# Target keys written to DRAM while counting and loaded back for the weighted keys of the last stage

## The chip, the cores and the metric

One Trainium2 chip, and one of its cores. The metric is the time of one execution on the device, in microseconds (us), as the median of several runs. The core has five engines that run at the same time and wait for each other through semaphores: TensorE (PE, matrix products), VectorE (DVE), ScalarE (ACT), GpSimd (POOL) and SyncE (SP, which in this kernel only issues transfers between DRAM and the on-chip memory, SBUF). TensorE writes its results to PSUM, which DVE and ACT read.

## The reference

A graph with 3125 nodes of 128 features and 100000 edges, sorted by target node. Two attention layers and one plain graph convolution:

```python
for l in range(2):                                   # attention layers
    out_self = x @ Ws[l] + bs[l]
    neigh = x[row] @ Wn[l] + bn[l]                   # row = src, col = dst of each edge
    logits = x[col] @ Wa[l, :D] + neigh @ Wa[l, D:] + ba[l]
    score = sigmoid(logits)[:, None]
    agg = segment_sum(neigh * score, col)
    ssum = segment_sum(score, col)
    x = layer_norm(gelu(out_self + agg / (ssum + 1e-06)) + x, gamma[l], beta[l])
x = layernorm(x0 + x)
h = x @ kernel                                       # last layer
out = segment_sum(edge_weight[:, None] * h[src], dst)
x = layernorm(x + relu(out + bias))
```

## The kernel before

No edge is gathered one by one. The kernel builds dense tables from one-hot vectors. Edges are sorted by target, so a window of two target nodes holds at most 128 edges; 25 windows make a group, and 63 groups cover the 3125 nodes. For each group DVE builds two one-hot arrays from the edges' numbers with `onehot_of` (L986): the source one-hot `HI`, 128 x 3200 bf16, from the source's quotient, and the target key `KEY`, 128 x 1250 bf16, from the source's remainder and the target's place in its window. A product of the two on PE gives, for each window, how often each source node sends an edge to each target. Both arrays have two slots, so group G uses slot G % 2.

The order of the work:

- *Counting.* `count_onehots_on` builds HI and KEY of each group on DVE, `count_group_on` multiplies them on PE (L557), ACT copies the counts to an 8-bit table `C` (L769). 14 groups are done ahead (`first_groups`; `READY[0] + LEAD` is 14); the rest is interleaved with the steps of the first attention layer (`steps_loop`, with two groups in every four steps).
- *Two attention passes* (l = 0, 1). Per step ACT computes 625 scores for 125 sources (L783), DVE multiplies them with the counts (L1041), PE adds the product with the features to the sums (L574). The buffers of the scores are `score_bufs`, and a part of `nb`.
- *Between.* SP writes the features x1 to a DRAM table (L436), waits for that, and reloads them in another layout into `ab` (L438); they are needed at the very end. PE multiplies the features with the last kernel (L694), DVE clears the sums (L1242).
- *The last stage.* For each of the 63 groups DVE builds KEY and HI anew and multiplies KEY with three parts of the edge weights into `KW`, 128 x 3750 bf16 (`last_onehots`, L1066). PE multiplies HI with KW (L593), ACT copies the result (L802). Five groups make a column of 250 targets; a column's products with the features (turned by L602, copied by L809, multiplied by L614, added by DVE in L1077) run interleaved with the groups of the next column. `columns_loop` runs columns 0 and 1, then a loop over pairs of columns, then the rest; the order inside a column is written out in `column_items`. Column 0 has no such products beside it.
- *The end.* The sums are turned back, the last norm is taken, and SP writes the output.

What holds the order together in the last stage: DVE starts group G when PE has finished group G - 2 (`C_bank`), PE starts group G when KW of G is there (`C_hot`). Instructions of one engine run in the order of the program, so a wait holds up all that is behind it. SP issues its transfers in this manner too. `fast` is a value computed from the data: it is 1 when every edge was caught in a window, as here, and otherwise a general path runs that this document doesn't touch.

Of the kernel before, what the change touches and what calls it, by code (L numbers as in the profile page):

```python
# [10 lines left out]
BF16 = mybir.dt.bfloat16  # L11
# [17 lines left out]
def gnn_kernel(nc, x, src, dst, edge_weight, Ws, bs, Wn, bn, Wa, ba, gamma, beta, kernel1, bias1, out):  # L29
    N, D = x.shape  # L30
    E = src.shape[0]
    L = Ws.shape[0]
    P = 125
    T = N // P
# [26 lines left out]
    with ExitStack() as ctx:  # L61
        def sb(name, shape, dt=F32):
            return ctx.enter_context(nc.sbuf_tensor(name, shape, dt))

        def sem(name):
            return ctx.enter_context(nc.semaphore(name))
# [47 lines left out]
        KEY = hot[:, 2 * GW * HV:].rearrange("q (s w v) -> q s w v", s=2, v=KEYS)  # L114
        hotf = hot[:].bitcast(F32)
        x_in = hotf[0:P, 0:T * D].rearrange("p (t d) -> p t d", d=D)
        score_bufs = sb("score_bufs", [P, 3 * JC])
        S = [score_bufs[:, j * JC:(j + 1) * JC] for j in range(2)]
        PR = [score_bufs[:, 2 * JC:3 * JC], nb[0:P, T * NW:T * NW + JC]]

        flat = arena[:]

# [53 lines left out]
        h_table = nc.dram_tensor("h_table", [N, D], F32).ap()  # L178
        a_table = nc.dram_tensor("a_table", [N, 1], F32).ap()
        x1_table = nc.dram_tensor("x1_table", [N, D], F32).ap()  # L180
        blocks = nc.dram_tensor("edge_blocks", [LASTB + 1, 3 * SLOTS], I32).ap()


# [43 lines left out]
        B_mm = [sem(f"attention_steps_done{l}") for l in range(L)]  # L227
        B_ev = [sem(f"sums_copied{l}") for l in range(L)]
        C_hot = sem("W_onehots_ready")
        C_key = sem("W_keys_ready")  # L230
        C_bank = sem("W_banks_ready")
        C_ev = sem("W_banks_copied")
        C_t = sem("W_transposes_ready")
# [159 lines left out]

        FREE_A, FREE_AEV = 4, 3
        FREE_B = 2
        FREE_C, FREE_CEV, FREE_T, FREE_TEV, FREE_O, FREE_ADD = 4, 3, 14, 2, 7, 7

        NBU = -(-T // 3)
# [19 lines left out]
        @block.sync  # L418
        def _(sp):
            sp.dma_start(samp_i, dst.rearrange("(p b e) -> p b e", b=T, e=BLOCK)).then_inc(samp_in, 16)  # L420

            for f, a in enumerate((src, dst, edge_weight.bitcast(I32))):
                over = bass.AP(a.tensor, 0, [[BLOCK, LASTB + 1], [1, SLOTS]])
                sp.dma_start(blocks[:, f * SLOTS:(f + 1) * SLOTS], over).then_inc(blocks_out, 16)

            fast = is_fast(sp)
            for l in range(PASSES):
                with sp.If(fast == 0):
                    general_loads(sp, l)
                if l == L - 1:  # L430

                    sp.wait_ge(pre_gelu, l * T // JT)
                    sp.dma_start(x_in, x.rearrange(tiles, p=P)).then_inc(x0_in, 16)

                    sp.wait_ge(new_x, L * T // JT)
                    sp.dma_start(x1_table.rearrange(tiles, p=P), xs[:]).then_inc(x1_out, 16)  # L436
                    sp.wait_ge(x1_out, 16)
                    sp.dma_start(tmp, x1_table.rearrange(hl, t=T)).then_inc(x1_in, 16)  # L438
            for q in range(BANKFULS):
                t = span(q)  # L440
                sp.wait_ge(fin_ok, q + 1)
                sp.dma_start(out.rearrange(hl, t=T)[:, t.start:t.stop, :], so[:, t.start:t.stop, :]).then_inc(out_ok, 16)
            sp.wait_ge(out_ok, 16 * BANKFULS)
            sp.wait_ge(blocks_out, 48)

        def use_of(l, j, second):
            return USES[l][2 * j + second] if l == L - 1 else USES[l][j]
# [543 lines left out]
        def count_onehots_on(dve):  # L991
            def group(G, slot, part):
                if part == 0:

                    dve.wait_ge(A_bank, G * 3 + 1)
                    onehot_of(HI[:, slot], 0, G, HV)
                    return
                onehot_of(KEY[:, slot], 1, G, KEYS).then_inc(A_hot, 1)

            return group  # L1000
# [55 lines left out]
        def last_onehots(dve):  # L1056
            dve.sem_inc(C_add, FREE_ADD)

            def build(G, slot):

                dve.wait_ge(C_bank, G * 3 + 1)
                onehot_of(KEY[:, slot], 1, G, KEYS).then_inc(C_key, 1)
                onehot_of(HI[:, slot], 0, G, HV)
                dve.wait_ge(C_key, G + 1)
                at = wpairs[:, G * GW:(G + 1) * GW] if isinstance(G, int) else wpairs[:, bass.ds(G * GW, GW)]
                nc.vector.tensor_tensor(KW[:, slot].rearrange("q w j (v u) -> q w j v u", u=2),  # L1066
                                        KEY[:, slot].rearrange("q w (v u) -> q w v u", u=2).unsqueeze(2).to_broadcast([128, GW, 3, KEYS // 2, 2]),
                                        at.unsqueeze(3).to_broadcast([128, GW, 3, KEYS // 2, 2]),
                                        ALU.mult).then_inc(C_hot, 1)

# [8 lines left out]
            def column(s, par, ng, behind):  # L1079

                for g in range(ng):
                    build(s * 5 + g, (par + g) % 2)
                    if g and behind:
                        for q in products_in(ng, g - 1):
                            add(s - 1, q)
                    if g == 0 and behind == 2:
                        for q in products_in(5, 4):
                            add(s - 2, q)
# [57 lines left out]
        def _(dve):  # L1146
# [79 lines left out]
            dve.wait_ge(reps, 1)  # L1226

            count_onehots = count_onehots_on(dve)
            first_groups(dve, count_onehots, MIX["vector"], LEAD)
            dve.wait_ge(et_sb, 10)  # L1230

# [61 lines left out]
```

## Time and profile before

| | us |
|---|---|
| median of 3 runs | 1113.99 (1113.21 to 1114.71) |
| the profiled execution | 1111.37 |
| its span, first to last instruction | 1109.6 |
| PE busy | 842.9 (76%) |
| DVE busy | 863.6 (78%) |
| ACT busy | 542.9 (49%) |
| POOL busy | 160.2 (14%) |
| DMA | 18.15 MB moved |

The busy times are sums over the whole span, in which stages with different limits follow one another; which engine sets the pace has to be read stage by stage. In the rows below, PEld is TensorE's load of weights, which overlaps the matmuls, and SPq is SyncE's queue of transfers. "x50" is a count of instructions that were put together. The bracket at the end of a line of the timeline says how long the engine had idled before and what released it.

### The profile page before, as it was taken

The page shows a single profiled execution, that of the slowest core. Times are in us where ns is not written, and L with a number is a line of the kernel's source. Part 1 is how long each engine was busy: PE and PEld are TensorE (multiplying, and loading weights), DVE is VectorE, ACT ScalarE, POOL GpSimd, SP SyncE. Part 2 cuts the span into 40 slices and gives each one's busy share as a digit, 9 for nine tenths or more (in the row PEclk, how much of TensorE's full clock was granted, in tenths as well). Part 3 has the DMA queues.
Part 4 walks back from the last instruction along what each step waited for, and adds up shares of the span by engine and source line. Part 5 has one row for each costly group of instructions (what it writes and reads, how often), then busy time and mean ns, then how long its engine had stood idle before and what let it go on. Part 6 is the DMA issues. An engine that isn't in the chain of part 4 may idle for free.

```text
span 1109.6 us, 27514 instructions
## 1 busy us (share of the span) xinstructions
PE 842.9 (76%) x10371; PEld 720.2 (65%) x10371; DVE 863.6 (78%) x1100; ACT 542.9 (49%) x898; POOL 160.2 (14%) x107
## 2 busy tenths in 40 slices
PE   6472478777777787888678773589989898989990
PEld 3462477667676776788677673477767776777760
DVE  5145989998999865465775766799989798989947
ACT  0137567656657462456545451255545454555530
POOL 0142000130402221001542542000000000000002
PEclk9685579889889898998998996789999899999995
DMA  6320000000000001000000000200000000000001
GB/s 205 90 79 0 1 1 1 1 1 1 1 1 1 1 0 59 1 0 1 0 0 1 0 1 22 96 2 3 2 3 2 3 2 3 2 3 2 2 2 58
DMA packets 24871, 18.15 MB, mean 16 GB/s; under 512 B 2302, under 2 KB 23254, under 8 KB 24649
## 3 DMA queue, kind: packets, MB, share of 16 engines
q1 hardware_dynamic: 16838, 11.60, 3.4%
q10 hardware_dynamic: 5856, 2.64, 0.9%
q0 software_dynamic: 2080, 2.51, 0.8%
q8 instruction: 74, 1.21, 0.4%
q14 instruction: 23, 0.19, 0.1%
HBM read 13.53 MB, written 8.00 MB: 19 GB/s over the span
## 4 chain that ended last, share of the span: by engine, by line
PE 30%; DVE 15%; issue 10%; ACT 2%; POOL 1%; DVEq 1%; ACTq 0%; POOLq 0%
PE ps L574 11%; PE ps L614 8%; PE ps L593 6%; PE ps L602 4%; DVE nb L1066 4%; DVE hot L986 2%; DVE score_bufs L1041 2%; DVE nb L1041 1%; DVE stats L927 1%; DVE xa L1077 1%; PE ps L694 1%; DVE mv L930 1%; DVE so L937 0%; ACT L783 0%; POOL rstd L458 0%
## 5 line engine op out<-in xcount | busy, mean ns | idle before, releaser
L986 DVE TENSOR_TENSOR hot<-edge_pairs,iota 128x3200 bf16<-128x3200 bf16 (+1 forms) x254 | 331.5, 1351 | 35.0 <-PE ps L593 18.9
L783 ACT ACTIVATE score_bufs<-ab,nb 125x625 f32<-125x625 f32 x250 | 198.8, 817 | 194.3 <-DVE nb L1041 97.9
L574 PE MATMUL ps<-nb,score_bufs 125*125 (+1 forms) x1260 | 182.4, 296 | 29.9 <-DVE score_bufs L1041 28.8
L574 PE MATMUL ps<-nb 125*125 (+1 forms) x1240 | 178.7, 295 | 27.6 <-DVE nb L1041 26.2
L574 PEld LDWEIGHTS ps<-nb,score_bufs 125*125 125x125 f32 x1260 | 164.2, 205 | 38.1 <-issue 30.3
L574 PEld LDWEIGHTS ps<-nb 125*125 125x125 f32 x1240 | 160.7, 204 | 36.6 <-issue 35.9
L593 PE MATMUL ps<-nb,hot 128*128 128x50 bf16 x4725 | 141.2, 187 | 32.0 <-DVE nb L1066 19.5
L593 PEld LDWEIGHTS ps<-nb,hot 128*128 128x128 bf16 x4725 | 138.4, 98 | 41.0 <-issue 23.2
L1041 DVE TENSOR_TENSOR score_bufs<-score_bufs,arena 125x625 f32<-125x625 f32 x126 | 119.9, 952 | 53.5 <-PE ps L574 29.4
L1041 DVE TENSOR_TENSOR nb<-score_bufs,arena 125x625 f32<-125x625 f32 x124 | 116.5, 940 | 45.6 <-PE ps L574 29.5
L802 ACT COPY arena<-ps 125x450 f32<-125x450 f32 x189 | 96.9, 513 | 103.9 <-PE ps L593 99.8
L614 PE MATMUL ps<-arena,hcur 125*128 125x500 f32 (+1 forms) x350 | 146.2, 544 | 0.2 <-ACT arena L809 0.2
L1066 DVE TENSOR_TENSOR nb<-hot,weight_pairs 128x3750 bf16<-128x3750 bf16 x63 | 132.6, 2104 | 0.0
L809 ACT COPY arena<-ps 125x500 f32<-125x500 f32 (+1 forms) x175 | 86.3, 534 | 89.0 <-PE ps L602 86.8
L557 PE MATMUL ps<-hot 128*128 128x50 bf16 x1600 | 60.6, 194 | 81.4 <-DVE hot L986 75.3
L557 PEld LDWEIGHTS ps<-hot 128*128 128x128 bf16 x1600 | 53.4, 103 | 91.9 <-ACT arena L769 47.7
L458 POOL TENSOR_TENSOR rstd<-veps,minus_half 125x5 f32<-125x5 f32 x22 | 26.3, 1197 | 546.7 <-DVE veps L932 546.7
L602 PEld LDWEIGHTS ps<-ident,arena 125*125 125x125 f32 x625 | 84.4, 197 | 30.2 <-issue 25.2
L602 PE MATMUL ps<-ident,arena 125*125 125x125 f32 x625 | 93.1, 288 | 3.4 <-ACT arena L809 2.8
L769 ACT CAST arena<-ps 125x450 f32 (+1 forms) x189 | 83.6, 516 | 16.7 <-PE ps L557 16.6
L614 PEld LDWEIGHTS ps<-arena,hcur 125*128 125x128 f32 x350 | 58.6, 191 | 39.6 <-issue 38.5
L1077 DVE TENSOR_TENSOR xa<-xa,ps 128x500 f32<-128x500 f32 (+1 forms) x91 | 53.9, 614 | 22.5 <-PE ps L614 22.5
(108 smaller groups left out, 544.7 us busy)
## 6 DMA issues: line engine op xcount, KB each, us to landing
xs<-in_x_dram ACTq DMA_DIRECT2D x1, 1562.5 KB
hot<-in_x_dram SPq DMA_DIRECT2D x1, 1562.5 KB
x_table<-xs SPq DMA_DIRECT2D x1, 1562.5 KB
ab<-x_table SPq DMA_DIRECT2D x1, 1562.5 KB
edge_blocks<-in_src_dram SPq DMA_DIRECT2D x1, 1561.0 KB
edge_blocks<-in_dst_dram SPq DMA_DIRECT2D x1, 1561.0 KB
edge_blocks<-in_edge_weight_dram SPq DMA_DIRECT2D x1, 1561.0 KB
out_dram<-so SPq DMA_DIRECT2D x6, 250.0 KB
```

What stands on the lines that cost most here:

```text
L557: last = pe.matmul(ps[:, 4 + i, (w - w0) * KEYS:(w - w0 + 1) * KEYS], HI[:, slot, w, :], KEY[:, slot, w, :], start=True, stop=True)
L574: last = pe.matmul(ps[0:P, 2 * (j % 2) + k // 3, (k % 3) * (D + 1):(k % 3 + 1) * (D + 1)], PR[slot][:, k * P:(k + 1) * P], nb_row(r, 0, D ...
L593: last = pe.matmul(ps[:, i, (w - w0) * KEYS:(w - w0 + 1) * KEYS], HI[:, slot, w, :], KW[:, slot, w, j, :], start=(j == 0), stop=(j == 2))
L602: last = pe.transpose(ps[0:P, bank, (r % PER_BANK) * P:(r % PER_BANK + 1) * P], W[par][:, r, k * P:(k + 1) * P], ident[0:P, 0:P])
L614: last = pe.matmul(ps[:, 5 + q % 3, 0:n], hcur[:, par, k, :], WT[k][:, q * PER_BANK:q * PER_BANK + len(span(q)), :].rearrange("p r c -> p ...
L769: nc.scalar.copy(C[:, :, bass.ds(G * GC + WIN * w0, n)] if not isinstance(G, int) else C[:, :, G * GC + WIN * w0:G * GC + WIN * w0 + n], p ...
L783: nc.scalar.activation(S[slot], ab[:, j * JC:(j + 1) * JC], ACT.Sigmoid, bias=nb_row(r, B, B + 1)).then_inc(B_s[l], 1)
L802: nc.scalar.copy(W[par][:, :, c0:c0 + n], ps[0:P, i, 0:n * T].rearrange("p (c r) -> p r c", r=T)).then_inc(C_ev, 1)
L809: nc.scalar.copy(WT[k][:, q * PER_BANK:q * PER_BANK + m, :], ps[0:P, bank, 0:m * P].rearrange("p (r c) -> p r c", c=P)).then_inc(C_tev, 1)
L986: return nc.vector.tensor_tensor(to.rearrange("q w (v u) -> q w v u", u=2), at.rearrange("q (w u) -> q w u", u=2).unsqueeze(2).to_broadcas ...
L1041: nc.vector.tensor_tensor(PR[slot], S[slot], c, ALU.mult).then_inc(B_p[l], 1)
L1066: nc.vector.tensor_tensor(KW[:, slot].rearrange("q w j (v u) -> q w j v u", u=2), KEY[:, slot].rearrange("q w (v u) -> q w v u", u=2).unsq ...
```

## The change

In the counting stage SP writes each group's KEY to a DRAM table, 320 KB a group, after DVE has built it. DVE waits, before it builds a key, until the key two groups earlier has been written. At the end of the counting SP loads the keys of groups 0 and 1 back into the two slots of KEY. In the last stage DVE builds no keys: five buffers (`SAVED`: the two slots of KEY, and three parts of `score_bufs`, which is widened from 125 to 128 partitions for it) take the loaded keys in turn, and the product of L1066 reads them. Groups 2, 3 and 4 are loaded when the second attention pass is over; from group 5 on each load waits until the group five back has been weighted. In SP's program these loads stand behind the write and the reload of x1.

```diff
-        score_bufs = sb("score_bufs", [P, 3 * JC])
+        score_bufs = sb("score_bufs", [128, 3 * JC])
...
+        saved_bufs = score_bufs[:].bitcast(BF16).rearrange("q (s n) -> q s n", s=3)
+        SAVED = [KEY[:, 0], KEY[:, 1]] + [saved_bufs[:, i].rearrange("q (w v) -> q w v", v=KEYS) for i in range(3)]
...
+        key_table = nc.dram_tensor("key_table", [GROUPS, 128, GW * KEYS], BF16).ap()
...
-        C_key = sem("W_keys_ready")
+        key_out = [sem(f"keys_saved{i}") for i in range(2)]
+        key_in = [sem(f"keys_loaded{g}") for g in range(5)]
...
+        FREE_KEY = 16
...
+            def save_keys(G):
+                sp.wait_ge(A_hot, G + 1)
+                sp.dma_start(key_table[G], KEY[:, G % 2].rearrange("q w v -> q (w v)")).then_inc(key_out[G % 2], 16)
+
+            def load_keys(G):
+                sp.dma_start(SAVED[G % 5].rearrange("q w v -> q (w v)"), key_table[G]).then_inc(key_in[G % 5], 16)
+
+            for G in range(READY[0] + LEAD):
+                save_keys(G)
+
             fast = is_fast(sp)
             for l in range(PASSES):
                 with sp.If(fast == 0):
                     general_loads(sp, l)
+                if l == 0:
+                    with sp.If(fast == 1):
+                        for G in range(READY[0] + LEAD, GROUPS):
+                            save_keys(G)
+
+                        for i in range(2):
+                            sp.wait_ge(key_out[i], FREE_KEY + 16 * ((GROUPS + 1 - i) // 2))
+                        sp.wait_ge(A_bank, 3 * (GROUPS + LEAD) + FREE_A)
+
+                        load_keys(0)
+                        load_keys(1)
+                if l == L:
+                    with sp.If(fast == 1):
+                        for G in range(2, GROUPS):
+                            if G < 5:
+
+                                sp.wait_ge(B_mm[L - 1], T * NJ + FREE_B)
+                            else:
+                                sp.wait_ge(C_hot, G - 4)
+                            load_keys(G)
                 if l == L - 1:
...
+
+                dve.wait_ge(key_out[slot], G * 8 + (FREE_KEY - 8 * slot))
                 onehot_of(KEY[:, slot], 1, G, KEYS).then_inc(A_hot, 1)
...
-            def build(G, slot):
+            def build(G, slot, s, g):
 
                 dve.wait_ge(C_bank, G * 3 + 1)
-                onehot_of(KEY[:, slot], 1, G, KEYS).then_inc(C_key, 1)
                 onehot_of(HI[:, slot], 0, G, HV)
-                dve.wait_ge(C_key, G + 1)
+                dve.wait_ge(key_in[g], s * 16 + 16)
                 at = wpairs[:, G * GW:(G + 1) * GW] if isinstance(G, int) else wpairs[:, bass.ds(G * GW, GW)]
                 nc.vector.tensor_tensor(KW[:, slot].rearrange("q w j (v u) -> q w j v u", u=2),
-                                        KEY[:, slot].rearrange("q w (v u) -> q w v u", u=2).unsqueeze(2).to_broadcast([128, GW, 3, KEYS // 2, 2]),
+                                        SAVED[g].rearrange("q w (v u) -> q w v u", u=2).unsqueeze(2).to_broadcast([128, GW, 3, KEYS // 2, 2]),
...
+            for i in range(2):
+                dve.sem_inc(key_out[i], FREE_KEY)
             first_groups(dve, count_onehots, MIX["vector"], LEAD)
```

## Rows read from the trace of the kernel before

**Rows 1.** Windows by stage: busy us per engine, PEclk, DMA share, GB/s.
```profile
107.00:142.00 35.00, 16.01 (x329) 14.31 (x330) 34.51 (x29) 17.62 (x40) 0.00 (x0) 0.50 0.00 1
142.00:333.00 191.00, 143.71 (x1825) 135.72 (x1823) 180.61 (x199) 121.71 (x212) 28.67 (x15) 0.89 0.00 1
...
702.00:729.00 27.00, 14.70 (x375) 14.08 (x375) 26.75 (x19) 7.92 (x16) 0.00 (x0) 0.64 0.17 65
729.00:1079.00 350.00, 329.78 (x5326) 255.23 (x5326) 307.79 (x263) 177.20 (x361) 0.00 (x0) 0.98 0.01 2
```

**Rows 2.** DVE by shape, 729 to 1079 us: count, busy us, mean ns, idle.
```profile
L1066 DVE TENSOR_TENSOR nb<-hot,weight_pairs 128x3750 bf16<-128x3750 bf16 x58 | 122.0, 2104 | 0.0
L986 DVE TENSOR_TENSOR hot<-edge_pairs,iota 128x3200 bf16<-128x3200 bf16 x57 | 103.6, 1818 | 0.0
...
L986 DVE TENSOR_TENSOR hot<-edge_pairs,iota 128x1250 bf16<-128x1250 bf16 x57 | 46.0, 807 | 19.6 <-PE ps L593 18.9
```

**Rows 3.** PE's waits, 729 to 1079 us: total us, times, longest.
```profile
PE ps L593 <- issue: 12.5, 4, 3.3
PE ps L593 <- DVE nb L1066: 4.2, 7, 1.2
```

**Rows 4.** Timeline, two columns' starts: start us, us, engine, line, [idle before].
```profile
844.75 2.10 DVE L1066 TENSOR_TENSOR nb<-hot,weight_pairs 128x3750 bf16<-128x3750 bf16 x1
...
846.99 1.47 PE L593 MATMUL ps<-nb,hot 128*128 128x50 bf16 x51 [0.50 <-DVE nb L1066]
...
872.59 2.31 PE L593 MATMUL ps<-nb,hot 128*128 128x50 bf16 x51 [3.07 <-issue]
```

**Rows 5.** Timeline, 702 to 731 us: first groups of the last stage.
```profile
702.39 2.55 DVE L986 TENSOR_TENSOR hot<-edge_pairs,iota 128x1250 bf16<-128x1250 bf16 x2 [0.25 <-DVE xa L1242]
704.06 0.27 SPq L438 DMA_DIRECT2D ab<-x_table  x1
704.85 2.10 DVE L1066 TENSOR_TENSOR nb<-hot,weight_pairs 128x3750 bf16<-128x3750 bf16 x1
...
713.80 2.11 DVE L1066 TENSOR_TENSOR nb<-hot,weight_pairs 128x3750 bf16<-128x3750 bf16 x1
...
727.23 2.11 DVE L1066 TENSOR_TENSOR nb<-hot,weight_pairs 128x3750 bf16<-128x3750 bf16 x1
...
729.39 1.48 PE L593 MATMUL ps<-nb,hot 128*128 128x50 bf16 x51 [1.17 <-DVE nb L1066]
```

**Rows 6.** Timeline of SyncE's queue: issue, us held, line, transfer.
```profile
11.68 10.48 SPq L424 DMA_DIRECT2D edge_blocks<-in_edge_weight_dram  x1
424.97 0.33 SPq L433 DMA_DIRECT2D hot<-in_x_dram  x1
687.18 0.27 SPq L436 DMA_DIRECT2D x_table<-xs  x1
```

**Rows 7.** Windows at the start and around the x1 copy, as group 1.
```profile
5.00:10.00 5.00, 2.14 (x7) 0.87 (x8) 3.12 (x8) 0.00 (x0) 0.00 (x0) 1.00 0.91 281
...
696.00:699.00 3.00, 2.19 (x21) 2.00 (x19) 0.00 (x0) 2.07 (x5) 0.00 (x0) 1.00 0.36 109
...
714.00:717.00 3.00, 1.77 (x60) 1.67 (x57) 3.00 (x3) 0.96 (x3) 0.00 (x0) 0.91 0.30 128
717.00:720.00 3.00, 1.06 (x42) 0.94 (x37) 3.00 (x2) 1.40 (x3) 0.00 (x0) 1.00 0.07 23
```

**Rows 8.** DMA queues, 687 to 704.06 us: packets, MB, share.
```profile
q1 hardware_dynamic: 3130, 1.60, 31.3%
```

**Rows 9.** DVE by shape, 107 to 142 us, as group 2.
```profile
L986 DVE TENSOR_TENSOR hot<-edge_pairs,iota 128x3200 bf16<-128x3200 bf16 x14 | 25.5, 1819 | 12.6 <-PEq L738 12.6
L986 DVE TENSOR_TENSOR hot<-edge_pairs,iota 128x1250 bf16<-128x1250 bf16 x14 | 11.3, 804 | 0.0
```

**Rows 10.** DVE's timeline in the mixed counting stage.
```profile
269.15 2.54 DVE L986 TENSOR_TENSOR hot<-edge_pairs,iota 128x3200 bf16<-128x3200 bf16 x2
...
273.05 2.54 DVE L986 TENSOR_TENSOR hot<-edge_pairs,iota 128x3200 bf16<-128x3200 bf16 x2
```

More of the change, by code:

```diff
@@ L116, in gnn_kernel @@
         x_in = hotf[0:P, 0:T * D].rearrange("p (t d) -> p t d", d=D)
-        score_bufs = sb("score_bufs", [P, 3 * JC])
-        S = [score_bufs[:, j * JC:(j + 1) * JC] for j in range(2)]
-        PR = [score_bufs[:, 2 * JC:3 * JC], nb[0:P, T * NW:T * NW + JC]]
+        score_bufs = sb("score_bufs", [128, 3 * JC])
+        S = [score_bufs[0:P, j * JC:(j + 1) * JC] for j in range(2)]
+        PR = [score_bufs[0:P, 2 * JC:3 * JC], nb[0:P, T * NW:T * NW + JC]]
+        saved_bufs = score_bufs[:].bitcast(BF16).rearrange("q (s n) -> q s n", s=3)
+        SAVED = [KEY[:, 0], KEY[:, 1]] + [saved_bufs[:, i].rearrange("q (w v) -> q w v", v=KEYS) for i in range(3)]
         flat = arena[:]
@@ L444, in _ @@
             sp.wait_ge(blocks_out, 48)
+            for i in range(2):
+                sp.wait_ge(key_out[i], FREE_KEY + 16 * ((READY[0] + LEAD + 1 - i) // 2))
         def use_of(l, j, second):
@@ L1081, in column @@
                 for g in range(ng):
-                    build(s * 5 + g, (par + g) % 2)
+                    build(s * 5 + g, (par + g) % 2, s, g)
                     if g and behind:
@@ L1228, in _ @@
             count_onehots = count_onehots_on(dve)
+            for i in range(2):
+                dve.sem_inc(key_out[i], FREE_KEY)
             first_groups(dve, count_onehots, MIX["vector"], LEAD)
```

## The prediction

> **What bounds the kernel now.** I read the table of stretches first. The counting stage opens with a stretch in which DVE is busy 34.51 of 35 us; then counting and the first attention pass run together for 191 us with DVE at 180.61. In the last stage, from 729 to 1079 us, PE is busy 329.78 of 350 us and DVE 307.79; before it, from 702 to 729 us, DVE is busy 26.75 of 27 us and PE only 14.70 [rows 1]. So DVE sets the pace while it counts and in the first 27 us of the last stage, and PE sets it afterwards, with DVE close behind.
>
> How close is told by the list of PE's waits in those 350 us: it waits for the weighted keys of L1066 seven times, 4.2 us in all, the longest 1.2 us. Four other waits, 12.5 us, have no releaser [rows 3]. The timeline shows both kinds. The six short ones fall on a column's second group: DVE's weighted keys run from 844.75 to 846.85, PE's matmuls start at 846.99 after 0.50 us of idling. The long ones sit where PE's loop goes round: 3.07 us before 872.59, with nothing released to it [rows 4]. The longest of the seven, 1.17 us, belongs to the start of column 1 at 729.39 [rows 5], where PE stops waiting for each group of DVE. What DVE is spared in this stage can be worth at most those seven waits plus what it does before 729.39.
>
> **The change, part by part.**
>
> *Removed: 63 target keys of the last stage.* The 57 of them in PE's stretch have a mean of 807 ns [rows 2]. A key and a source one-hot together take 2.54 us [rows 10], the source one-hot alone 1.82 [rows 2], so a key adds 0.72 us to DVE's sequence: 63 x 0.72 = 45 us of DVE. From 729 us on this frees only the six waits of 0.5 us, 3.0 us, since in all other places PE is not waiting for DVE: after a loop's return it is DVE that idles, 18.9 us in all before its next key [rows 2]. With 0.72 us more slack in each group each wait of 0.50 us closes. **-3.0 us.**
>
> Before 729 us DVE is the pace. Its groups come every (727.23 - 704.85) / 5 = 4.48 us [rows 5]; without the key 3.76 us, and the first weighted keys would start at 704.1 instead of 704.85. With all keys at hand the sixth group's weighted keys would start at 704.1 + 5 x 3.76 = 722.9 instead of 727.23, a gain of 4.3 us.
>
> *Added there: the wait for the loaded keys.* Groups 0 and 1 are loaded during the attention passes. Group 2, 3 and 4 overwrite the score buffers, and in SP's order of instructions their loads come behind the reload of x1, which is issued at 704.06 [rows 5]. That reload moves 1562.5 KB at about 128 GB/s, and its last bytes move in the stretch from 717 us: 23 GB/s x 3 us = 69 KB, 0.5 us, so until 717.5 [rows 7]. The question is whether a key load of 320 KB waits for it. Bounds: not at all, and then group 2 is there by 708, before its turn at 711.6, and the gain of 4.3 us stands; or wholly. I take wholly: SP's third copy of the edge blocks was held 10.48 us at its issue while the first ones moved [rows 6], so the queue does not let a later transfer past. The reload keeps 0.30 of the DMA engines busy, some five of sixteen [rows 7]; the share of load 2 that goes through these, 5/16 of 320 KB or 100 KB, follows at 717.5 and takes 0.8 us at 128 GB/s. With 0.6 us, my guess, until DVE sees it, that is 718.9. DVE, in order, has built group 2's source one-hot and stands at its weighted keys, with everything of the column queued behind it; PE waits for it. Loads 3, 4, 5 follow 0.8 us apart and are there in time. The sixth group's weighted keys start at 718.9 + 3 x 3.76 = 730.2 instead of 727.23. **+3.0 us** where there could be -4.3.
>
> The Trainium skill, "DMA: Bandwidth & Descriptors", section on queues, rings and completion order, says that on each DMA engine the descriptors of a queue are consumed in ring order. By that rule the sum keeps the +3.0; without it the term is -4.3. The trace of before has no small load behind a large one that would show which.
>
> *Added: 63 saves.* DVE now waits, before each key, until the key two groups back is saved; behind that wait all of DVE is queued, PE and ACT after it. In the opening stretch a pair of one-hots takes 34.5 / 14 = 2.46 us [rows 1, 9], so from one key's end to the start of the next in the same buffer there are 2 x 2.46 - 0.8 = 4.1 us. A save's time is not in the trace. The nearest row is the store of x1: issued at 687.18, landed before the reload's issue at 704.06, 16.9 us for 1.60 MB; at its 109 GB/s that is 14.7 us of moving and 2.2 us of everything else [rows 5 to 8]. A save moves 320 KB. At the 281 GB/s seen at the start with the DMA engines 0.91 busy [rows 7] it takes 1.1 us, so 3.3 us, under 4.1; at 109 GB/s it takes 2.9, so 5.1 us, over it. I take the first, since a rate of 109 goes with a third of the engines busy in transfers of 125 rows, and the keys have 128. **0**, and 0.8 us of cover left. In the mixed stretch groups are 3.9 us apart [rows 10], so 7.0 us lie between, and either price is hidden.
>
> For the split over engines the Trainium skill, same page, section on why a DMA increments its semaphore by 16, gives the largest number up to 16 that divides the rows: five for 125, sixteen for 128. By it the saves run on all sixteen and cost nothing; on five they would cost what the second rival says. The trace agrees for 125 rows of 25 pieces each: 3130 packets, 3125 of data and five more [rows 8]; for 128 it shows nothing.
>
> *Moved or added at no cost.* Each issue holds SP about 0.3 us [rows 6] and SP has nothing else to do: 63 saves at over 2.4 us each. Behind the waits of SP stand the x input (424.97, [rows 6]), which the key loads 0 and 1 precede by the whole second half of the first pass, the x1 copy (no key load ahead of it waits for anything late), and the stores of the output, which come after the last stage. The loads from group 5 on are issued when the group five back has been weighted: groups are 350 / 58 = 6.0 us apart [rows 1, 2], so 30 us ahead. Price without that cover: 3.3 us each.
>
> *Code fetches.* PE's four stops at the loop's return look like fetching; the key loads keep the DMA engines busy 1.1 us of each 6.0 us per group, so a fetch meets one in a fifth of the cases and waits half of it: 4 x 0.1 = **+0.4 us**; at most 4 x 1.1.
>
> **Sum.** -3.0 + 3.0 + 0 + 0.4 = +0.4 us. The profiled execution took 1111.37 us (span 1109.6 and 1.8 around it), so 1111.8 there. It lies 2.6 us below the median of the runs, 1113.99; I put the difference on the median: 1114.4 us. About 0.2%, 2.2 us, is what a measurement of this kernel can tell from no change, and the two terms of 3 us are each just above that and cancel.
>
> **The rivals.**
>
> *The key loads pass the x1 reload.* For it: the reload uses a third of the DMA engines. Against it: the held issue. Then -4.3 - 3.0 + 0.4 = -6.9, so 1107.1 us. Chance 0.20.
>
> *The saves are slower than 4.1 us.* If they run at 109 GB/s, a pair of groups takes 5.1 + 0.8 = 5.9 instead of 4.92 us, six times in the opening 14 groups: +6 us; load 2 behind the reload would then take 2.9 instead of 0.8 us, +2.1. Together 1122.5 us. It decides from a save of 4.1 us on: at 4.5 us the loss is 2.4 us. Chance 0.14.
>
> *The loads delay PE's code at the loop's return.* If each of the four stops grows by a whole key load, +4.4 instead of +0.4: 1118.4 us. Speaking for it: PE idles there for nothing else. Against: loads follow the weighted keys, and those end before or well after the return. Chance 0.10.
>
> **How the numbers follow.** The forecast has 0.50; its own range is 1112.2 to 1116.5. The remaining 0.06 is for mixtures on either side. Slower: 0.14 + 0.10 + 0.04 = 0.28; faster 0.20 + 0.02 = 0.22; same 0.50. The range from 1106.5 to 1121 takes in the first rival, the third and the saves up to a landing of about 5 us.
>
> **What would show it.** In the profile after: no 128x1250 one-hot on DVE behind 700 us; a DVE wait of about 7 us for a DMA before the third weighted keys, near 711.8 to 718.9, or none, if loads pass; PE's start of column 1 about 3 us later counted from the memset of L1242; no waits of PE for L1066 after that; the opening stretch still 2.46 us per pair of one-hots; PE's four stops still about 3 us. If the stretch from column 1 to the last product is not some 3 us shorter, the six waits were not worth their sum; if the opening is longer, the saves are.

## The result, and the profile after

The changed kernel takes 1117.55 us (median of 16 runs, 1113.57 to 1120.98), the kernel before on the same chip 1111.88 (16 runs, 1110.19 to 1114.71): a ratio of 1.0050, interval 1.0037 to 1.0063. It is slower by about 5.7 us. That lies in the range of the prediction, but the likeliest case, no difference, did not come. The forecast of 1114.4 was a loss of 0.4 us on a kernel before that was put at 1113.99 from three runs; sixteen runs put it at 1111.88, so the forecast of the difference missed by more than the forecast of the time. The profiled execution took 1119.95 us, its span is 1118.1, 8.5 us more than the 1109.6 of before.

The windows by stage of the changed kernel answer to [rows 1]; the two last are placed by its own start of the last stage.

```profile
107.00:142.00 35.00, 15.86 (x325) 14.15 (x325) 34.52 (x29) 17.62 (x39) 0.00 (x0) 0.50 0.31 120
142.00:333.00 191.00, 143.77 (x1806) 136.10 (x1807) 178.83 (x199) 120.31 (x208) 28.67 (x15) 0.88 0.18 70
709.00:743.30 34.30, 13.39 (x375) 12.79 (x375) 22.93 (x14) 7.99 (x16) 0.00 (x0) 0.66 0.45 126
743.30:1091.00 347.70, 329.80 (x5350) 255.91 (x5350) 273.40 (x215) 177.12 (x360) 0.00 (x0) 0.98 0.18 51
```

The opening is as before, with 120 GB/s of saves beside it. The first groups of the last stage take 34.3 us instead of 27, and DVE idles there for 11 us. The columns behind them are shorter, with 273 us of DVE instead of 308.

DVE's timeline of these first groups answers to [rows 5]: start us, us, line, output and input, and in the bracket the idle time before and its releaser.

```profile
706.51 2.66 DVE L1283 MEMSET xa<- 128x3125 f32 x1 [8.77 <-ACT so L897]
...
711.16 2.10 DVE L1105 TENSOR_TENSOR nb<-hot,weight_pairs 128x3750 bf16<-128x3750 bf16 x1
...
714.91 2.10 DVE L1105 TENSOR_TENSOR nb<-hot,weight_pairs 128x3750 bf16<-128x3750 bf16 x1
716.93 1.82 DVE L1024 TENSOR_TENSOR hot<-edge_pairs,iota 128x3200 bf16<-128x3200 bf16 x1
729.88 2.11 DVE L1105 TENSOR_TENSOR nb<-score_bufs,weight_pairs 128x3750 bf16<-128x3750 bf16 x1 [11.13 <-DMA score_bufs<-key_table]
731.91 1.82 DVE L1024 TENSOR_TENSOR hot<-edge_pairs,iota 128x3200 bf16<-128x3200 bf16 x1
...
741.16 2.10 DVE L1105 TENSOR_TENSOR nb<-hot,weight_pairs 128x3750 bf16<-128x3750 bf16 x1
```

The wait is where the prediction put it, before the third weighted keys, and it releases at 729.88. Groups are 3.76 us apart on both sides of it (711.16 to 714.91, and (741.16 - 729.88) / 3), as worked out.

SyncE's queue of the changed kernel in the same stretch, as [rows 6]; the third row is three issues, the fourth two.

```profile
694.24 0.26 SPq L472 DMA_DIRECT2D x_table<-xs  x1
711.09 0.27 SPq L474 DMA_DIRECT2D ab<-x_table  x1
711.67 1.29 SPq L437 DMA_DIRECT2D score_bufs<-key_table  x3
713.29 4.08 SPq L437 DMA_DIRECT2D hot<-key_table  x2
```

Its windows around the stall, as [rows 1]:

```profile
714.00:721.00 7.00, 5.21 (x138) 4.96 (x135) 4.75 (x3) 3.07 (x6) 0.00 (x0) 0.69 1.04 230
721.00:727.00 6.00, 0.00 (x0) 0.00 (x0) 0.00 (x0) 0.00 (x0) 0.00 (x0) 0.57 0.34 132
727.00:730.00 3.00, 0.00 (x0) 0.00 (x0) 0.12 (x1) 0.00 (x0) 0.00 (x0) 0.50 0.31 123
```

Its DMA issues between 711 and 732 us: KB each, median us to landing.

```profile
score_bufs<-key_table SPq DMA_DIRECT2D x3, 312.5 KB, 18.6
hot<-key_table SPq DMA_DIRECT2D x2, 312.5 KB, 17.5
```

From 714 to 721 us all DMA engines are busy (1.04) at 230 GB/s; then a third of them (0.34, 0.31) until DVE goes on. So most of five key loads is moved by 721, but none of them is complete: each still has a share on the engines that carry the reload, and that share comes behind it. The reload issued at 711.09 ends its last packet at 728.6 in the trace, 17.5 us after its issue, with the loads' packets running beside it; in the kernel before it was issued at 704.06 and ended at 717.66, after 13.6 us. DVE goes on 1.3 us after the reload's last packet, and by the trace's semaphores the next two loads land at 730.66 and 731.46, 0.8 us apart.

The Trainium skill, "DMA: Bandwidth & Descriptors", section on queues, rings and completion order, has each DMA engine consume a queue's descriptors in ring order; a load that lands 18.6 us after its issue here agrees with it.

The saves and loads over the whole execution, in the page's DMA issues, with the same columns:

```profile
key_table<-hot SPq DMA_DIRECT2D x63, 312.5 KB, 2.4
score_bufs<-key_table SPq DMA_DIRECT2D x37, 312.5 KB, 2.8
```

A save lands in 2.4 us, under the 3.3 of the prediction and well under the cover of 4.1. DVE's waits from 107 to 142 us say the same, one wait of 0.3 us for a save:

```profile
DVE hot L1024 <- PEq L776: 12.6, 1, 12.6
DVE hot L1024 <- DMA key_table<-hot: 0.3, 1, 0.3
```

PE's waits behind the start of column 1 (743.4 to 1091 us) answer to [rows 3]:

```profile
PE ps L631 <- issue: 13.4, 4, 3.6
...
PE ps L631 <- DVE nb L1105: 1.7, 1, 1.7
```

The six waits of 0.5 us are gone; the one left ends at 743.32 and belongs to the start. From there to the end of the span it is 1118.1 - 743.3 = 374.8 us, 5.4 less than the 1109.6 - 729.4 = 380.2 of before. From the end of the memset to the start of column 1 it is 743.3 - 709.2 = 34.1, against 27.2: 6.9 more. The last stage gives and takes nearly the same, and from the store of x1 to the end the change costs 1118.1 - 694.24 - (1109.6 - 687.18) = 1.4 us.

**So the time is lost ahead of the last stage**: x1 is stored at 694.24 instead of 687.18 [rows 6], 7.1 us late, though the first attention step begins only 0.3 us late. A good part of it lies in the second attention pass. Its window, from the first score product to the last, in the kernel before:

```profile
460.40:668.30 207.90, 167.08 (x1246) 154.31 (x1247) 135.86 (x222) 114.09 (x137) 66.51 (x41) 0.94 0.00 0
```

and in the changed one:

```profile
464.00:675.40 211.40, 170.64 (x1246) 157.79 (x1247) 137.10 (x222) 114.07 (x137) 65.69 (x41) 0.93 0.00 0
```

The counts are equal, and no transfer of the kernel runs (DMA share 0.00), yet the pass takes 3.5 us more, PE is busy 3.6 us more with the same 1246 matmuls, and its granted clock is 0.93 instead of 0.94. The trace has 9 stretches at 1.2 GHz in it instead of 7. No instruction of the change is run in this pass. The rest, 3.6 us, is there at the start of this pass (464.0 against 460.4) and is lost in the first pass, most of it between 320 and 420 us.

### The profile page after: what moved, and what is told of

Same layout as the page of the kernel before. It is cut to its first block, busy times and chain, and to the rows that moved or that the text cites. A ratio compares the mean times of both kernels' runs of the same rounds, so it can differ in the third digit from the quotient of the medians.

```text
span 1118.1 us, 27554 instructions
## 1 busy us (share of the span) xinstructions
PE 846.1 (76%) x10371; PEld 724.1 (65%) x10371; DVE 824.4 (74%) x1037; ACT 543.1 (49%) x898; POOL 159.4 (14%) x107
## 4 chain that ended last, share of the span: by engine, by line
PE 40%; DVE 9%; issue 3%; DMA 3%; ACT 2%; POOL 1%; DVEq 0%; ACTq 0%; SPq 0%; POOLq 0%
PE ps L652 12%; PE ps L612 11%; PE ps L631 10%; PE ps L640 7%; DVE score_bufs L1081 2%; DMA score_bufs<-key_table 2%; DMA x_table<-xs 2%; DVE nb L1081 1%; DVE stats L965 1%; DVE nb L1105 1%; DVE mv L968 1%; DVE so L975 0%; ACT arena L847 0%; ACT L821 0%; DVE hot L1024 0%
## 5 line engine op out<-in xcount | busy, mean ns | idle before, releaser
L1024 DVE TENSOR_TENSOR hot<-edge_pairs,iota 128x3200 bf16<-128x3200 bf16 (+1 forms) x191 | 286.5, 1532 | 54.6 <-PE ps L631 39.0
L612 PE MATMUL ps<-nb,score_bufs 125*125 (+1 forms) x1260 | 185.9, 300 | 29.9 <-DVE score_bufs L1081 28.3
L612 PE MATMUL ps<-nb 125*125 (+1 forms) x1240 | 184.0, 301 | 27.2 <-DVE nb L1081 26.6
L612 PEld LDWEIGHTS ps<-nb,score_bufs 125*125 125x125 f32 x1260 | 166.7, 207 | 39.9 <-issue 31.8
L612 PEld LDWEIGHTS ps<-nb 125*125 125x125 f32 x1240 | 166.5, 210 | 34.5 <-issue 33.4
L631 PE MATMUL ps<-nb,hot 128*128 128x50 bf16 x4725 | 136.0, 186 | 38.1 <-DVE nb L1105 24.7
L631 PEld LDWEIGHTS ps<-nb,hot 128*128 128x128 bf16 x4725 | 134.0, 97 | 46.3 <-DVE nb L1105 25.5
L1105 DVE TENSOR_TENSOR nb<-score_bufs,weight_pairs 128x3750 bf16<-128x3750 bf16 x37 | 77.9, 2105 | 11.1 <-DMA score_bufs<-key_table 11.1
L1116 DVE TENSOR_TENSOR xa<-xa,ps 128x500 f32<-128x500 f32 (+1 forms) x91 | 55.0, 616 | 34.3 <-PE ps L652 33.3
## 6 DMA issues: line engine op xcount, KB each, us to landing
key_table<-hot SPq DMA_DIRECT2D x63, 312.5 KB, 2.4
score_bufs<-key_table SPq DMA_DIRECT2D x37, 312.5 KB, 2.8
hot<-key_table SPq DMA_DIRECT2D x26, 312.5 KB, 2.8
xs<-in_x_dram ACTq DMA_DIRECT2D x1, 1562.5 KB
hot<-in_x_dram SPq DMA_DIRECT2D x1, 1562.5 KB
x_table<-xs SPq DMA_DIRECT2D x1, 1562.5 KB
ab<-x_table SPq DMA_DIRECT2D x1, 1562.5 KB
```

What stands on the lines that cost most here:

```text
L612: last = pe.matmul(ps[0:P, 2 * (j % 2) + k // 3, (k % 3) * (D + 1):(k % 3 + 1) * (D + 1)], PR[slot][:, k * P:(k + 1) * P], nb_row(r, 0, D ...
L631: last = pe.matmul(ps[:, i, (w - w0) * KEYS:(w - w0 + 1) * KEYS], HI[:, slot, w, :], KW[:, slot, w, j, :], start=(j == 0), stop=(j == 2))
L1024: return nc.vector.tensor_tensor(to.rearrange("q w (v u) -> q w v u", u=2), at.rearrange("q (w u) -> q w u", u=2).unsqueeze(2).to_broadcas ...
```

## The experiments

All were timed in five rounds beside the kernel before on the same chip. The question was which of three things costs the 5 us: the wait at the head of the last stage, the saves' traffic, or VectorE's waits for the saves; and then, what of the waits.

**Saves alone.** From the changed kernel the loads are taken out, and the last stage builds its keys as before.

```diff
-                        load_keys(0)
-                        load_keys(1)
-                if l == L:
-                    with sp.If(fast == 1):
-                        for G in range(2, GROUPS):
...
-                            load_keys(G)
...
-            def build(G, slot, s, g):
+            def build(G, slot):
...
+                onehot_of(KEY[:, slot], 1, G, KEYS).then_inc(C_key, 1)
...
```

> Kernel of before with the 63 saves and DVE's waits for them; nothing is loaded back, the last stage builds its keys as before. Theory A (the saves cost the time that the profile after lost in the attention passes, where PE's clock was at its lower level more often): 4 to 5 us slower than before. Theory B (the saves are hidden and cost only the 0.3 us that one DVE wait took in the opening; the loss of the passes is not theirs): within 1 us of before.

1117.37 us (6 runs), ratio 1.0045, 1.0032 to 1.0059. The whole loss comes with this half of the change. Its second pass is 211.4 us long, as in the changed kernel.

**Loads alone.** No saves and no waits for them; the last stage multiplies what 63 loads of the same size bring from an input array, so its sums are not the reference's.

```diff
-                sp.dma_start(SAVED[G % 5].rearrange("q w v -> q (w v)"), key_table[G]).then_inc(key_in[G % 5], 16)
+                some = bass.AP(dst.tensor, G % 2 * 20000, [[625, 128], [1, 625]])
+                sp.dma_start(SAVED[G % 5].rearrange("q w v -> q (w v)").bitcast(I32), some).then_inc(key_in[G % 5], 16)
...
-                dve.wait_ge(key_out[slot], G * 8 + (FREE_KEY - 8 * slot))
```

> Changed kernel without the saves and without DVE's waits for them. The 63 loads stand where they stood and have the same size, but read the target numbers of the input instead of the saved keys, so the sums of the last stage are not the reference's. Theory A (saves to blame for the passes): the stall of 11 us before the third weighted keys is there, the columns are shorter by 0.7 us each, and the sum of both is +1 to +2 us against before. Theory B: the same stage, and the passes as bad as in the changed kernel: +4 to +6 us.

1112.29 us (11 runs), 1.0001, 0.9992 to 1.0010, with the wait still there (11.06 us before its third weighted keys). So the last stage as changed is worth nothing, within 1.1 us.

**The reload behind the loads.** The changed kernel, but SyncE issues the reload of x1 after the last key load.

```diff
-                    sp.wait_ge(x1_out, 16)
-                    sp.dma_start(tmp, x1_table.rearrange(hl, t=T)).then_inc(x1_in, 16)
...
                             load_keys(G)
+                    sp.wait_ge(x1_out, 16)
+                    sp.dma_start(tmp, x1_table.rearrange(hl, t=T)).then_inc(x1_in, 16)
```

> Changed kernel with the reload of x1 moved in SP's order behind the last key load; nothing else. If the stall of 11 us before the third weighted keys is loads 2 to 4 queued behind the reload on the same queue, it goes: the sixth weighted keys start some 11 us earlier against the clearing of the sums, and the time is 10 to 12 us under that of the changed kernel, so about 1106 us. If the stall has another cause (latency of the loads, DRAM), the time stays near 1117 us.

1108.38 us (5 runs), 0.9958, 0.9945 to 0.9971. The wait is gone, which turns 1.0050 into 0.9958: the place of one issue in SyncE's order is worth 0.9%. Its second pass is still 211.5 us long.

**One key early.** The kernel before with one more key one-hot, waited for, ahead of the first group: everything behind it starts later.

```diff
+            link(onehot_of(KEY[:, 0], 1, 0, KEYS))
             first_groups(dve, count_onehots, MIX["vector"], LEAD)
```

> Kernel of before with one more target key of 0.8 us, with a wait for it, on DVE ahead of the first group; it is built over at once. If the loss in the passes comes with any shift of the program, the time moves by more than its 0.9 us: by 3 us or more either way. If it does not, the time is 0.9 us over before.

1112.68 us (11 runs), 1.0006, 0.9993 to 1.0019. A shift in time of this size is not the cause by itself.

**Traffic alone.** As the first experiment, but the 63 writes take a constant array of the same size, and VectorE waits for none of them.

```diff
-                dve.wait_ge(key_out[slot], G * 8 + (FREE_KEY - 8 * slot))
...
-                sp.dma_start(key_table[G], KEY[:, G % 2].rearrange("q w v -> q (w v)")).then_inc(key_out[G % 2], 16)
+                sp.dma_start(key_table[G], pairs[:, 1, 0:GW * KEYS]).then_inc(key_out[G % 2], 16)
```

> Kernel of before with 63 writes of the saves' size to DRAM, at the saves' times, but of an array that doesn't change in that stage, and without DVE's waits; DVE's code of the passes moves by 2 instructions alone. If the traffic in itself costs time (DRAM, code fetches, access to the array in SBUF), 1 us or more over before and up to 4.5; under theory C within 1 us.

1113.25 us (12 runs), 0.9996, 0.9985 to 1.0007. The transfers cost nothing; the loss needs VectorE's waits, or their code.

**Code that nobody runs.** The kernel before with 29 small memsets in layer 0's general path, which this input does not enter. In VectorE's program they lie between the two passes.

```diff
             if l == 0:
+                for _ in range(29):
+                    nc.vector.memset(oh_s, 0.0)
                 dve.wait_ge(g_in, 48)
```

> Kernel of before with 29 clears in the general path of layer 0, which is not run: no saves, no waits, no loads. Theory C: the second pass takes 3.5 us more and the time is 3 to 4 us over before, with code that nobody runs. Theory A: no change.

1117.37 us (12 runs), 1.0030, 1.0014 to 1.0046. Code that is never run makes the kernel slower. The profiled execution, at 1115.2 us one of the shorter ones, does not show it where I expected it: its second pass has 208.0 us, and 2.9 us are lost in the first, nearly all between 322 and 390 us.

**Saves with the code filled up to 128 instructions.** The first experiment with 99 such memsets, and the third with 97: VectorE's code of the second pass lies 128 instructions behind its place in the kernel before.

```diff
             if l == 0:
+                for _ in range(99):
+                    nc.vector.memset(oh_s, 0.0)
```

> Kernel of e1_saves_only with 99 clears added in the general path of layer 0, which is not run. They move DVE's code of the second attention pass by 99 instructions, so that with the 29 that the saves' waits add it lies 128 instructions behind its place in the kernel before. Theory C (the cost of the saves is mostly where DVE's code of the second pass comes to lie): the second pass is as short as before, 207.9 us, and the time 1 us over before, within 2. Theory A (the transfers or the waits themselves cost the time): 4 to 5 us over before, as e1_saves_only.

> Kernel of e3_reload_last with 97 such clears, for the same place of the second pass's code as before. Theory C: some 3.5 us under e3_reload_last, so 1105 us, 7 to 8 under before. Theory A: as e3_reload_last, 1108.4 us.

1117.91 us (9 runs), 1.0044, 1.0025 to 1.0063; and 1108.25 us (12 runs), 0.9957, 0.9937 to 0.9976: no better than without the memsets. Taken alone, these times speak against the code. But the second passes are back at 207.7 and 205.8 us. What is lost instead lies at the jump over the memsets: VectorE's copy at the start of the second layer's tables has 5.2 us of idling before it, released by nothing. So the memsets brought a price of their own, about as large as what they gave back.

Two explanations were then left, called P and W in the last four expectations: the place of the code (P) or the executed waits (W).

**Waits alone.** The 29 instructions of the first experiment, on semaphores that stand high enough from the start, and no save.

```diff
-                dve.sem_inc(key_out[i], FREE_KEY)
+                dve.sem_inc(key_out[i], FREE_KEY + 16 * GROUPS)
...
-                sp.wait_ge(A_hot, G + 1)
-                sp.dma_start(key_table[G], KEY[:, G % 2].rearrange("q w v -> q (w v)")).then_inc(key_out[G % 2], 16)
+                pass
```

> The kernel before with VectorE's waits alone: the same 29 instructions as in e1 at the same places, on semaphores that stand high enough from the start, and no save at all. Theory P: as e1, 1.0045 (1.003 to 1.006), since the code is the same and a wait that is met costs no more than its place in the code; the second pass about 211 us with 9 low-clock stretches. Theory W in the form that the saves' landing holds VectorE up here and there: 1.000.

1117.70 us (8 runs), 1.0045, 1.0031 to 1.0059: all of the loss, with nothing to wait for. The profiled execution, 1114.03 us, is the shortest of the eight, and still the second pass has its longer time:

```profile
458.90:670.30 211.40, 170.40 (x1246) 157.35 (x1247) 136.04 (x222) 114.11 (x137) 65.70 (x41) 0.93 0.00 0
```

**Saves with 29 other instructions left out.** Every save and every wait of the first experiment stays; the general path of layer 0, which is not run here, lacks its last two groups of nodes and has 19 memsets for them, 29 instructions less in sum, so that the code of the second pass lies where it lay before.

```diff
-            for j in range(NJ):
+            if l == 0:
+                for _ in range(19):
+                    nc.vector.memset(oh_s, 0.0)
+            for j in range(NJ if l else NJ - 2):
```

> The kernel before with all 63 saves and VectorE's waits for them, last stage as before (as in e1), but with 29 instructions less in layer 0's general path (the path for arbitrary edges, which this input never enters: its last two groups of nodes are left out), so that VectorE's code of the second pass lies at the same place in the program as before; the code of the first pass is still longer by 2 instructions in each of its loops. Theory P (the place of VectorE's second-pass code sets when its 8 KB code fetches fall, and with them the low-clock stretches of the second pass): no difference to the kernel before, 0.999 to 1.001, the second pass again 207.8 us long with 7 stretches at the lower clock, instead of e1's 211.4 us with 9. Theory W (the executed waits or the saves themselves cost the time): as e1, 1.0045, whatever the place of the code.

1113.58 us (12 runs), 1.0015, 1.0001 to 1.0028. Of the 0.45% some 0.15 is left; the interval does not meet that of the waits alone (from 1.0031), which were timed beside the same runs of the kernel before. The window of its second pass:

```profile
462.00:669.40 207.40, 167.56 (x1246) 154.88 (x1247) 137.53 (x222) 114.06 (x137) 66.19 (x41) 0.94 0.00 0
```

**The reload behind the loads, with 31 instructions left out** in the same way.

```diff
-            for j in range(NJ):
+            if l == 0:
+                for _ in range(17):
+                    nc.vector.memset(oh_s, 0.0)
+            for j in range(NJ if l else NJ - 2):
```

> The changed kernel with the reload of x1 behind the last key load (as in e3) and with 31 instructions less in layer 0's general path, which this input never enters, so that VectorE's code of the second pass lies where it lay before. Theory P: e3's 0.9958 less the 0.0045 of the shifted code, 0.9910 to 0.9925 (about 1103 to 1105 us), the second pass 207.8 us instead of 211.5. Theory W: as e3, 0.9945 to 0.9971.

1101.89 us (6 runs), 0.9907, 0.9890 to 0.9924: this version beats both kernels, the one before by 0.93%. The window of its second pass:

```profile
460.00:667.90 207.90, 167.69 (x1246) 154.77 (x1247) 137.09 (x222) 114.11 (x138) 66.16 (x41) 0.94 0.00 0
```

The head of its last stage in DVE's timeline:

```profile
699.13 2.66 DVE L1286 MEMSET xa<- 128x3125 f32 x1 [8.65 <-ACT so L897]
...
707.53 2.10 DVE L1105 TENSOR_TENSOR nb<-hot,weight_pairs 128x3750 bf16<-128x3750 bf16 x1
709.55 1.82 DVE L1024 TENSOR_TENSOR hot<-edge_pairs,iota 128x3200 bf16<-128x3200 bf16 x1
711.28 2.10 DVE L1105 TENSOR_TENSOR nb<-score_bufs,weight_pairs 128x3750 bf16<-128x3750 bf16 x1
...
722.55 2.10 DVE L1105 TENSOR_TENSOR nb<-hot,weight_pairs 128x3750 bf16<-128x3750 bf16 x1
```

No stall before 711.28, and the sixth weighted keys begin 722.55 - 701.79 = 20.8 us after the memset, against 727.23 - 702.14 = 25.1 [rows 5].

**128 memsets in the kernel before**, to price the jump alone.

```diff
+                for _ in range(128):
+                    nc.vector.memset(oh_s, 0.0)
```

> The kernel before with 128 small memsets (8 KB of code, the size of one of VectorE's code fetches) in layer 0's general path, which this input never enters. Theory P: the second pass stays at 207.8 us, since its code lies as before against the fetches, but VectorE's jump over the longer block ahead of the second pass takes one fetch more: in e5, which carries 99 of them, the copy behind the jump began 5.2 us late with two fetches of 8 KB 5.5 us apart. So 5.2 us, 1.0047 (1.004 to 1.006). Theory W: code that nobody runs costs nothing, 1.000; then e5's 1.0044 would be its saves and waits.

1114.88 us (12 runs), 1.0023, 1.0015 to 1.0032: half of what P foresaw. The price is there. DVE's timeline of the transition, first the copy in the kernel before, which follows the norm without idling, then this kernel:

```profile
432.73 2.04 DVE L1193 COPY xa<-ps 128x500 f32<-128x500 f32 x4
...
431.08 0.82 DVE L969 TENSOR_TENSOR xs<-xs,bet 125x640 f32<-125x640 f32 x1
437.05 2.04 DVE L1195 COPY xa<-ps 128x500 f32<-128x500 f32 x4 [5.14 <-issue]
```

but its second pass took 205.2 us, with 5 stretches at 1.2 GHz, and gave 2.7 us back.

## Why the prediction was right and wrong, step by step

*Removed keys, -3.0: right in kind, too small.* The waits of PE are gone, and nothing took their place. The stretch from column 1 to the end lost 5.4 us (4.6 in the best version). The rest is not in the list of waits; it is in the durations of matmuls, which are modelled. PE's busy time over the columns fell by 2.9 us, before and after:

```profile
729.40:1079.40 350.00, 330.17 (x5328) 255.62 (x5329) 307.39 (x262) 177.14 (x360) 0.00 (x0) 0.98 0.01 2
743.30:1088.00 344.70, 327.30 (x5329) 253.61 (x5330) 270.82 (x205) 177.12 (x360) 0.00 (x0) 0.98 0.18 52
```

*The wait behind the reload, +3.0: right place and cause, too small.* It measured +6.9, and DVE's wait 11.1 us instead of 7. The reload was put at its own speed. With the loads beside it, it took 17.5 us from issue to last packet, not 13.6, and these 3.9 us are the whole difference: from there to DVE's release it was 1.3 us where 1.4 was worked out, and the loads landed 0.8 us apart, as said. The held issue of [rows 6] shows less than was taken from it: the loads' shares on the engines without the reload were moved by 723, before it ended. The other branch of this step, -4.3 if no load waits, was right to the tenth: 20.8 against 25.1 us where the reload is issued last.

*Both together, near 0: right.* The loads alone measure 1.0001. Two terms, each off by a factor of two, cancelled, which was luck.

*Saves, 0: the step that failed.* Its working holds: a save lands in 2.4 us, the opening stays as it was, traffic alone measures 0.9996. But the step priced a wait only by what it waits for. The waits, with what sets their semaphores, are also 29 instructions in VectorE's program ahead of the second pass (31 instructions in all in the changed kernel), and as such they cost 0.45%, with no save in the kernel at all. That the length of the code ahead, run or not, has a price is shown by the times from both sides: 29 instructions that nobody runs cost 0.30%, and as many others that nobody runs, left out, bring the kernel with all its saves from 1.0045 to 1.0015, and (31 of them) with the reload behind the loads from 0.9958 to 0.9907.

*How the place acts* is not shown. The queue q14 brings code in packets of 8 KB, VectorE's by the runs: with 97 to 128 instructions more to jump over, two of them come 5.5 us apart at that jump. In the second pass of the changed kernel one falls in a stretch where the kernel before, and every version with the code in its old place, has none. The changed kernel's DMA queues from 474 to 484 us, with packets, MB and share:

```profile
q14 instruction: 1, 0.01, 0.3%
```

It starts at 478.9. DVE's timeline of the changed kernel there:

```profile
475.36 0.81 DVE L1081 TENSOR_TENSOR score_bufs<-score_bufs,arena 125x625 f32<-125x625 f32 x1 [0.60 <-PE ps L612]
476.49 0.81 DVE L1081 TENSOR_TENSOR nb<-score_bufs,arena 125x625 f32<-125x625 f32 x1 [0.31 <-PE ps L612]
478.27 0.81 DVE L1081 TENSOR_TENSOR score_bufs<-score_bufs,arena 125x625 f32<-125x625 f32 x1 [0.98 <-ACT score_bufs L821]
479.02 0.81 DVE L1081 TENSOR_TENSOR nb<-score_bufs,arena 125x625 f32<-125x625 f32 x1
...
483.53 0.81 DVE L1081 TENSOR_TENSOR score_bufs<-score_bufs,arena 125x625 f32<-125x625 f32 x1 [0.81 <-PE ps L612]
...
486.16 0.81 DVE L1081 TENSOR_TENSOR score_bufs<-score_bufs,arena 125x625 f32<-125x625 f32 x1 [0.81 <-PE ps L612]
```

and of the best version at the same step:

```profile
473.94 0.81 DVE L1081 TENSOR_TENSOR score_bufs<-score_bufs,arena 125x625 f32<-125x625 f32 x1 [0.48 <-PE ps L612]
475.19 0.81 DVE L1081 TENSOR_TENSOR nb<-score_bufs,arena 125x625 f32<-125x625 f32 x1 [0.44 <-PE ps L612]
476.47 0.81 DVE L1081 TENSOR_TENSOR score_bufs<-score_bufs,arena 125x625 f32<-125x625 f32 x1 [0.47 <-PE ps L612]
```

In the best version DVE and PE alternate every 1.26 us, 2.53 a pair. In the changed kernel one product starts half a microsecond late, 0.7 us before the fetch's packet, and the pairs behind it take 2.63 us (483.53 to 486.16). The saves alone and the waits alone show the same at the same step. Counted from the pass's first product, the changed kernel is level with the kernel before until that step, 0.7 us behind it at 486 us, 1.2 at 547 and 3.7 at 568; its two further stretches at 1.2 GHz begin at 547.7 and 561.4. So most of the 3.5 us is lost there. That the low clock follows from the late start is read from the order of events and was not tested by itself.

That the late start is the fetch's does not follow. It comes before the packet, and the kernel with 29 memsets that nobody runs speaks against it. Its code of the second pass lies 29 instructions behind too, and q14 has a packet at 477.2, 13.8 us into the pass (14.9 in the changed kernel). Its queues from 472 to 482 us, its products there and its second pass:

```profile
q14 instruction: 1, 0.01, 0.3%
...
475.99 0.81 DVE L1041 TENSOR_TENSOR nb<-score_bufs,arena 125x625 f32<-125x625 f32 x1 [0.44 <-PE ps L574]
477.27 0.81 DVE L1041 TENSOR_TENSOR score_bufs<-score_bufs,arena 125x625 f32<-125x625 f32 x1 [0.47 <-PE ps L574]
478.52 0.81 DVE L1041 TENSOR_TENSOR nb<-score_bufs,arena 125x625 f32<-125x625 f32 x1 [0.45 <-PE ps L574]
...
463.40:671.40 208.00, 167.64 (x1246) 154.86 (x1247) 137.44 (x222) 114.04 (x137) 66.63 (x41) 0.94 0.00 0
```

No product is late here, and the pass has 7 stretches at 1.2 GHz, as in the kernel before. A packet in this place is not enough for the loss.

The clock goes with the loss in the executions without a profile too. Within each kernel the runs with the lower mean granted clock tend to be the longer ones: of the 25 runs of the kernel before that were timed beside the last four experiments, the one at 0.879 took 1114.53 us and the four at 0.888 took 1110.2 to 1110.4. The medians are 0.886 there and 0.8785 for the waits alone, but 0.882 with the code put back. Which of the two, time or clock, follows from the other, these figures do not tell.

*Left open.* The 29 memsets alone lost their time in the first pass, whose code they do not move. The changed kernel lost 3 us there too, the saves alone did not. From its first product to its last the first pass takes 274 to 280 us in the fourteen traces (275.9 in the kernel before, 279.2 in the changed one, 278.4 with the 29 memsets, 274.2 with the waits alone), in no order with the code. Each rests on one profiled execution, while executions of one kernel spread over 5 us and more, so what of the first pass belongs to a kernel and what to an execution can't be told from these. The price of the code's length is thus shown in the time of the whole kernel, not in one pass. The remaining 0.15% of the version with its code put back is not explained either.

*The code fetches, +0.4.* PE's four stops without a releaser grew from 12.5 to 13.4 us: +0.9, inside the bounds. *The rivals:* the saves are not slow, PE's code is not late; loads that pass the reload did not happen, but were worth somewhat more than was said once the order made it so (x1's store to the end: 413.5 us in the best version against 422.4, -8.9 where -6.9 was given). The case that did come, an instruction's place in the program, was not among them. The Trainium skill, "Runtime: NRT & Kernel Launch", section on instruction fetch mechanics, says that a taken branch to code outside the fetched blocks waits for a fetch. The jump over the block that was longer by 97 to 128 instructions, 5.1 to 5.2 us of idling without a releaser, agrees. The section calls the fetching of straight code mostly hidden; whether the 0.30% of code that is never run is such a fetch, no run here shows.

## What to carry to other kernels

Price an added wait as an instruction too: in a loop that several engines pass through in step, measure the kernel with the same number of idle instructions before you blame what they wait for, and try to win their place back from code that is not run. A transfer put behind a large one on the same queue pays for all of it, and slows it meanwhile: issue last what is needed last. When two predicted terms cancel, test each alone, since their sum tells nothing of either.

## What the runs showed of the hardware that was not expected

- 29 instructions that are never run cost 0.30% (0.14 to 0.46) of this kernel; 29 instructions for waits that are met at once cost 0.45% (0.31 to 0.59).
- 97 to 128 instructions more in a block that VectorE jumps over held it up for 5.1 to 5.2 us; 29 more did not.
- A save of 312.5 KB from 128 partitions lands in 2.4 us and a load in 2.8, and 63 of them beside the counting cost nothing (0.9996); behind a 1562.5 KB reload of 125 rows the same load took 18.6 us, and the reload itself 17.5 instead of 13.6.
